# Differential attention with a routed feed-forward layer: the order of the maxima, the way of the shift, and who makes its parts

## What was changed

It has four parts. (1) In the plan, a maxima unit is taken ahead of all other streams when it is able, belongs to group 2 or a later one, and VectorE's planned work ends less than 800 ns ahead. (2) Twelve rounds of four matmuls whose result isn't used stand ahead of the first scores. (3) The shift of every group but the first goes through ring b, and ScalarE copies it to mT, in place of ring a and VectorE. (4) The two bf16 parts of the maxima of every group but the first are made by GpSimd, in place of VectorE.

```diff
@@ -39,6 +39,7 @@
 SHIFT_LAG = 6
 PIECE = 256
 LEAD, LAG = 0.3, 0.26
+SUPPLY = 800
 FAR = 1 << 40
 
 
@@ -221,12 +222,16 @@
 
     def before_vector(start):
 
-        nonlocal dve
+        nonlocal dve, pool
         if chain and start >= chain[0][0]:
             at, g, k = chain.pop(0)
             dve = max(dve, at) + 120
             dve_order.append(("chain", g, k))
-            if k < 2:
+            if g:
+                pool = max(pool, dve + 200) + 700
+                pool_order.append(("parts", g, None))
+                chained[g] = pool + 100
+            elif k < 2:
                 chain.insert(0, (dve + 150, g, k + 1))
             else:
                 chained[g] = dve + 150
@@ -256,7 +261,7 @@
         if kind == "max":
             return max(load_at.get(g, FAR), a_free[-NRING] + wake)
         if kind == "shift":
-            return max(chained[g] + wake, a_free[-NRING] + wake) if g in chained else FAR
+            return max(chained[g] + wake, b_free[-NRING_B] + wake if g else a_free[-NRING] + wake) if g in chained else FAR
         if kind == "score":
             t = g * NTILE + tile_of(what)
             if g not in shifted or t >= NSLOT and t - NSLOT not in slot_free:
@@ -303,6 +308,8 @@
             kind, g, what = "out", *outs.pop(0)[1:]
         else:
             name = min(able, key=lambda x: streams[x][head[x]][0] if head[x] < len(streams[x]) else FAR)
+            if "a" in able and streams["a"][head["a"]][1] == "max" and 1 < streams["a"][head["a"]][2] and dve < now + SUPPLY:
+                name = "a"
             _, kind, g, what = streams[name][head[name]]
             head[name] += 1
         now = soon
@@ -326,12 +333,20 @@
                         before_vector(FAR)
         elif kind == "shift":
             now += 60
-            dve = max(dve, now + fill) + 215
-            a_free.append(dve + 50)
-            dve_order.append((kind, g, what))
-            shifted[g] = dve + 4000
+            if g:
+                start = max(act, now + fill)
+                flush_copies(start)
+                act = max(act, start) + 240
+                b_free.append(act + 115)
+                act_order.append((kind, g, what))
+                shifted[g] = act + 4000
+            else:
+                dve = max(dve, now + fill) + 215
+                a_free.append(dve + 50)
+                dve_order.append((kind, g, what))
+                shifted[g] = dve + 4000
             if g == G - 1:
-                dve += 340 + 4600 + 3800 + 2400
+                dve = max(dve, now + fill) + 340 + 4600 + 3800 + 2400
                 dense_at["begin", 0] = dve + 100
         elif kind == "score":
             w, j = width(what), tile_of(what)
@@ -376,15 +391,17 @@
 
 
 PE_ORDER, DVE_ORDER, ACT_ORDER, POOL_ORDER = plan()
-A_PLACE, A_LAST, B_THROUGH, B_OUT = {}, {}, {}, {}
+A_LAST, B_SHIFT, B_THROUGH, B_OUT = {}, {}, {}, {}
 for k, (kind, g, what) in enumerate(x for x in DVE_ORDER if x[0] in ("max", "shift")):
     if kind == "shift":
-        A_PLACE["shift", g] = k
+        FIRST_SHIFT = k + 1
     else:
         A_LAST[g] = k
 for k, (kind, g, what) in enumerate(x for x in ACT_ORDER if x[0] != "copy"):
     if kind == "out":
         B_OUT[g] = k + 1
+    elif kind == "shift":
+        B_SHIFT[g] = k + 1
     else:
         B_THROUGH[g, tile_of(what)] = k + 1
 
@@ -688,7 +705,10 @@
 
             def shift(g):
 
-                sp.wait_ge(s_afree, A_PLACE["shift", g] + 1)
+                if g:
+                    sp.wait_ge(s_bfree, B_SHIFT[g])
+                else:
+                    sp.wait_ge(s_afree, FIRST_SHIFT)
                 for r in range(2):
                     sp.dma_start(a_b[ROWS + r:ROWS + r + 1, g % NBUF * nq:(g % NBUF + 1) * nq].rearrange("a (x q) -> a x q", q=P),
                                  mT[r * MAPS * NT:(r + 1) * MAPS * NT, :]).then_inc(s_shift, 16)
@@ -813,8 +833,18 @@
                                         in1=o_two[:, :, :, :], op=ALU.add).then_inc(s_ochain, 1)
 
             first_mask = True
+            def parts(g):
+
+                waited(s_mchain, 3 * g + 1)
+                nc.gpsimd.tensor_copy(m_part(0), m_neg[:, :].rearrange("p (h z) -> p h z", h=2)).then_inc(s_mchain, 1)
+                waited(s_mchain, 3 * g + 2)
+                nc.gpsimd.tensor_tensor(out=m_part(1), in0=m_neg[:, :].rearrange("p (h z) -> p h z", h=2), in1=m_part(0),
+                                        op=ALU.subtract).then_inc(s_mchain, 1)
+
             for kind, g, what in POOL_ORDER:
-                if kind == "mask":
+                if kind == "parts":
+                    parts(g)
+                elif kind == "mask":
                     slot = (g * NTILE + what) % NSLOT
                     waited(s_bfree, B_THROUGH[g, what])
                     nc.gpsimd.affine_select(out=probs[slot][:, 0:2, 0:P], in_=probs[slot][:, 0:2, 0:P], compare_op=ALU.is_ge,
@@ -899,6 +929,12 @@
                 nc.scalar.activation(o_tr[:, 4 * half:4 * half + 4, :, :].rearrange("p t c d -> p (t c d)"), ring_b[idx % NRING_B][:, :],
                                      ACT.Copy).then_inc(s_bfree, 1)
 
+            def copy_shift(g, idx):
+
+                act.wait_ge(s_shift, 32 * g)
+                act.wait_ge(s_bfill, COLS * (idx + 1))
+                nc.scalar.activation(mT[:, :], ring_b[idx % NRING_B][0:2 * MAPS * NT, 0:P], ACT.Copy).then_inc(s_bfree, 1)
+
             def score(g, unit, idx):
 
                 s, c0, c1, a, z = unit
@@ -923,6 +959,8 @@
                     continue
                 if kind == "out":
                     out_transposed(g, what, idx)
+                elif kind == "shift":
+                    copy_shift(g, idx)
                 else:
                     score(g, what, idx)
                 idx += 1
@@ -1041,10 +1079,8 @@
                     nc.vector.tensor_tensor(out=m_part(1), in0=m_neg[:, :].rearrange("p (h z) -> p h z", h=2), in1=m_part(0),
                                             op=ALU.subtract).then_inc(s_mchain, 1)
 
-            def copy_shift(g, idx):
-
-                if g:
-                    dve.wait_ge(s_shift, 32 * g)
+            def copy_first_shift(idx):
+
                 nc.vector.tensor_copy(mT[:, :], ring_a[idx % NRING][0:2 * MAPS * NT, 0:P]).then_inc(s_afree, 1)
 
             def invert_sums(g):
@@ -1065,7 +1101,7 @@
                 else:
                     dve.wait_ge(s_afill, COLS * (idx + 1))
                     if kind == "shift":
-                        copy_shift(g, idx)
+                        copy_first_shift(idx)
                     else:
                         take_max(g, what, idx % NRING).then_inc(s_afree, 1)
                         if g == 1 and what == MAX_ITEMS[1][12]:
@@ -1362,15 +1398,20 @@
             def shift_unit(g, idx):
 
                 pe.wait_ge(s_mchain, 3 * (g + 1))
-                pe.wait_ge(s_afree, idx - NRING + 1)
-                if g == 0:
+                if g:
+                    dst, filled = ring_b[idx % NRING_B], s_bfill
+                    pe.wait_ge(s_bfree, idx - NRING_B + 1)
+                    sums_in[idx % NRING_B] = [[True] * BANK for j in range(COLS)]
+                else:
+                    dst, filled = ring_a[idx % NRING], s_afill
+                    pe.wait_ge(s_afree, idx - NRING + 1)
                     pe.wait_ge(s_mirror, 32)
                 for h, unit_matrix in enumerate((identb, identb2)):
                     for r in range(2):
-                        last = nc.tensor.matmul(ring_a[idx % NRING][MAPS * NT * r:MAPS * NT * (r + 1), 0:P],
+                        last = nc.tensor.matmul(dst[MAPS * NT * r:MAPS * NT * (r + 1), 0:P],
                                                 m_parts[:, r, MAPS * NT * h:MAPS * NT * (h + 1)], unit_matrix[:, :],
                                                 start=h == 0, stop=h == 1)
-                        last.then_inc(s_afill, 1)
+                        last.then_inc(filled, 1)
 
             def score_unit(g, unit, idx):
 
@@ -1481,11 +1522,13 @@
                         pe.wait_ge(s_vcopy, TT)
                         keep_shape()
                 elif kind == "shift":
-                    shift_unit(g, a_idx)
-                    a_idx += 1
+                    shift_unit(g, b_idx if g else a_idx)
+                    a_idx, b_idx = (a_idx, b_idx + 1) if g else (a_idx + 1, b_idx)
                 elif kind == "score":
                     if b_idx == 0:
                         pe.wait_ge(s_vcopy, TT)
+                        for _ in range(12):
+                            keep_shape()
                     if what == score_units(0)[0]:
                         pe.wait_ge(s_shift, 32 * (g + 1))
                     score_unit(g, what, b_idx)
```

## The computation

```python
A1 = where(causal, einsum('bhnd,bhmd->bhnm', Q1, K1) * scaling, -inf)
A2 = where(causal, einsum('bhnd,bhmd->bhnm', Q2, K2) * scaling, -inf)
attn = softmax(A1) - lam * softmax(A2)
O = einsum('bhnm,bhmd->bhnd', attn, V)
O = O / sqrt(mean(O * O) + EPS) * rms_scale * (1 - LAMBDA_INIT)
x = layernorm(x + concat(O) @ Wo.T)
# router, capacity by top_k, then each token through its expert:
h = gelu(xt @ W1[e]) @ W2[e]
x = layernorm(x + gate * h)
```

## Where the time went without the edit

| | before |
|---|---|
| time, median of 3 runs | 600.09 us |
| profiled execution, its time | 598.43 us |
| its span | 596.7 us |
| TensorE busy in the span | 569.4 us (95%) |
| VectorE busy | 513.7 us (86%) |
| ScalarE busy | 410.7 us (69%) |
| GpSimd busy | 219.9 us (37%) |
| mean granted TensorE clock | 0.989 |

### Profiler output for the unedited kernel

One profiled execution on the slowest core, in us unless ns is written; L12 is line 12 of the kernel. 1 busy time (PEld: TensorE's weight loads), 2 busy tenths in 40 slices (PEclk: granted clock), 3 DMA queues, 4 the chain that ended last, 5 costly groups with the idle time before them and its releaser, 6 DMA issues.

```text
span 596.7 us, 23506 instructions
## 1 busy us (share of the span) xinstructions
PE 569.4 (95%) x9805; PEld 369.9 (62%) x9805; DVE 513.7 (86%) x1858; ACT 410.7 (69%) x818; POOL 219.9 (37%) x373
## 2 busy tenths in 40 slices
PE   9997999999999999999999999999889999999995
PEld 6453657665765657657576575765456464369994
DVE  5896999999999999999999999999867634779997
ACT  5864878879788797977979779797876757650000
POOL 4873153533544335453444534446434200000000
PEclk9988999999999999999999999999999999999998
DMA  5676720211202112021120211200000000000010
GB/s 163 183 261 214 217 83 5 82 49 37 83 5 82 46 40 83 5 83 41 46 82 5 82 34 53 83 4 4 3 1 3 1 1 0 2 0 2 19 37 19
DMA packets 18986, 33.44 MB, mean 56 GB/s; under 512 B 3888, under 2 KB 15024, under 8 KB 16720
## 3 DMA queue, kind: packets, MB, share of 16 engines
q1 hardware_dynamic: 18592, 31.75, 17.4%
q10 hardware_dynamic: 288, 0.20, 0.1%
HBM read 24.33 MB, written 7.34 MB: 53 GB/s over the span
## 4 chain that ended last, share of the span: by engine, by line
PE 69%; DVE 12%; ACT 8%; POOL 7%; issue 2%; DMA 2%; DVEq 0%; SPq 0%; POOLq 0%; ACTq 0%
PE bank L1419 20%; PE bank L1389 18%; PE bank L1356 15%; PE bank L1506 8%; ACT arena L915 6%; DVE o_all L1262 6%; PE bank L1400 2%; POOL o_all L774 2%; POOL arena L825 2%; POOL arena L769 2%; PE bank L1445 1%; POOL arena L820 1%; PE bank L1522 1%; DMA arena<-mT 1%; DVE o_all L1132 1%
## 5 line engine op out<-in xcount | busy, mean ns | idle before, releaser
L915 ACT ACTIVATE arena<-bank 128x512 f32<-128x512 f32 (+1 forms) x608 | 306.1, 597 | 62.2 <-PE bank L1389 58.0
L1356 PE MATMUL bank<-arena 72*32 72x512 bf16 (+15 forms) x3072 | 224.2, 316 | 1.6 <-DVE m_raw L1026 0.7
L1389 PE MATMUL bank<-arena 74*32 74x512 bf16 (+15 forms) x3072 | 220.1, 318 | 4.4 <-DMA arena<-mT 3.0
L1022 DVE CUSTOM_DVE_ANT_0 rest<-bank,causal 128x512 bf16<-128x512 f32 (+3 forms) x512 | 217.9, 484 | 5.4 <-PE bank L1356 4.9
L1419 PE MATMUL bank<-arena 128*32 128x256 f32 (+2 forms) x2304 | 180.9, 381 | 7.8 <-POOL arena L825 7.7
L1026 DVE TENSOR_REDUCE m_raw<-bank 128x1 f32<-128x512 f32 x256 | 164.6, 679 | 19.6 <-PE bank L1356 19.2
L1389 PEld LDWEIGHTS bank<-arena 74*32 74x32 bf16 x3072 | 91.0, 95 | 83.3 <-ACT arena L915 50.2
L820 POOL TENSOR_SCALAR_AFFINE_SELECT arena<-arena 128x256 f32<-128x256 f32 x128 | 54.5, 425 | 231.8 <-ACT arena L915 231.5
L1356 PEld LDWEIGHTS bank<-arena 72*32 72x32 bf16 x3072 | 94.1, 97 | 34.8 <-DVE m_raw L1026 5.3
L1419 PEld LDWEIGHTS bank<-arena 128*32 128x32 f32 x2304 | 80.6, 110 | 34.3 <-issue 14.0
L825 POOL TENSOR_TENSOR arena<-arena,cmp 128x256 int32<-128x256 int32 x128 | 93.8, 733 | 0.0
(11 more groups left out here) (148 smaller groups left out, 381.7 us busy)
## 6 DMA issues: line engine op xcount, KB each, us to landing
arena<-parts SPq DMA_DIRECT2D x90, 192.0 KB
parts<-arena SPq DMA_DIRECT2D x12, 384.0 KB, 6.3
arena<-first SPq DMA_DIRECT2D x12, 96.0 KB
parts<-arena SPq DMA_DIRECT2D x4, 288.0 KB, 4.4
w<-in_W SPq DMA_DIRECT2D x1, 1024.0 KB, 6.5
out<-o_all SPq DMA_DIRECT2D x3, 256.0 KB, 2.4
xT<-in_XT SPq DMA_DIRECT2D x2, 256.0 KB, 4.0
xT<-in_XT SPq DMA_DIRECT2D x1, 512.0 KB, 3.6
```

What stands on the lines that cost most here:

```text
L915: nc.scalar.activation(probs[tile % NSLOT][:, taken(c0, c1)[0], 0:z - a], ring_b[idx % NRING_B][:, 0:(c1 - c0) * (z - a)].rearrange("p (c ...
L1022: last = nc.vector.tensor_tensor_reduce(out=summed[:, slot, here], in0=src[:, here], in1=(causal2 if mirrored(c) else causal)[:, BANK - w: ...
L1356: last = nc.tensor.matmul(ring_a[idx % NRING][32 * j:32 * (j + 1), at:at + cols[j]], operand(q_op, first_q, g, ROWS, c, q0, q0 + 32), oper ...
L1389: last = nc.tensor.matmul(ring_b[idx % NRING_B][32 * j:32 * (j + 1), at + skip[j]:at + z - a], operand(k_op, first_k, g, SROWS, c, k0, k0 ...
```

## Expected

The prediction took TensorE and VectorE to bound the loop together. From 600.1 us it took 6 for the loop and 2 for the start, giving 592, set at 593 for the shift's longer way; 8 in 10 between 584 and 600.

## Timing with the edit

Change in run time: -1.4%.

The changed kernel takes 592.19 us (median of 4 runs, 590.74 to 593.88), against 600.13 us before (599.91 to 601.59). The ratio is 0.9864, with a 95% interval of 0.9832 to 0.9895. The profiled execution took 592.76 us, with a span of 591.0 us.

What follows compares the result with a forecast made beforehand.

Steps and rivals of the forecast that it cites:

- 0.63 us a group is taken off VectorE, and a third of what it gains arrives: 0.4 us a group, 6 us.: In the loop: three instructions leave VectorE; it needs 1.2 us less than 25.0 a group, a third arrives in 15 groups.
- The busy share of 96%: First third of the loop: VectorE works 23.9 us of a group's 25.0, so it and TensorE bound the loop together.
- Maxima first removes half of VectorE's wait.: In the loop: VectorE waits 1.05 us a group for products to take maxima from; about half goes, counted as 0.5 us.
- TensorE's own waits as almost none: In the loop: TensorE has almost no wait of its own, but its weight loads stand behind ScalarE for 35.9 us.
- The fill keeps the clock up, 2 us.: At the start, inside the wait for the shift's transfer: the clock stays up, about 2 of roughly 3 us come back.
- The way to the other side.: In 15 groups: TensorE stands at the shift or ScalarE starves, 0.25 us each more than saved, 604 us; slower 0.13.
- The forecast had put 1 us on this way.: In the sum: 592 us is taken as 593, for the longer way of the shift through GpSimd's queue.
- ScalarE did not starve either: Slower case in the loop: the shift's place in the scores' ring starves ScalarE; this or the shift stand gives 604 us.

## Afterwards

### Why the prediction was right in the time and wrong in the reason

The prediction was 593 us with a range of 584 to 600 us; the kernel took 592.19 us. Three of its steps missed, and that the number came out so close is luck: the loop gave a little more than was forecast, for another reason, and the start gave nothing.

**Main cause.** The change pays because TensorE's fixed order of work is a different one, in which ScalarE is not left so long without scores. Before, ScalarE stood 2.44 us in a group while TensorE made only maxima and products. The next mask on GpSimd then ended late, and a product waited 0.42 us for it. Over the kernel that wait was 7.7 us before and 2.7 us after, and a group went from 24.82 to 24.34 us. With the new order rule alone, and every operation on its old engine, the kernel took 591.3 to 594.5 us where the kernel before took 600.0. With the parts moved to GpSimd and the order kept, it took 601.2 against 600.8 us, and the 0.42 us wait and ScalarE's stand of 2.44 us stayed. In all five kernels with a new order whose traces can be read (the whole change, the change without one of its parts in three ways, and the order rule with the fill) the stand was 1.5 to 1.8 us, and the products' wait was gone from the loop or down to 0.4 us in all of it. The wait isn't the whole gain: in 14 groups TensorE's idle time fell from 6.2 to 3.1 us, of 6.8 us gained. The rest goes with weight loads that waited less for ScalarE (35.9 to 14.7 us from 100 to 400 us); this part was seen in the traces and not tested by itself.

**"0.63 us a group is taken off VectorE, and a third of what it gains arrives: 0.4 us a group, 6 us."** This step failed. The busy share of 96%, which is that of the first third of the loop (95% from 100 to 400 us), was read as a bound, but it was not one. With the order rule, the fill and all its work, VectorE ran at 97.9% and a group took 24.22 us. Moving the parts back to VectorE in the changed kernel gave 589.3 us, and moving the shift's copy back 592.5 us; their ratios to the kernel before (0.981 and 0.9847) have intervals that hold that of the whole change (0.9864). The 0.63 us was itself too large. It adds the durations of three instructions that overlap their neighbours on VectorE; from start to start they take 0.08, 0.10 and 0.20 us, 0.38 us together. The size forecast for the loop, 0.4 us in each of 15 groups, came out near the measured 0.48 us, but it was a fraction taken of the wrong sum.

**"Maxima first removes half of VectorE's wait."** Between 100 and 400 us the wait fell from 12.6 to 10.5 us, by a sixth. It did fall by half, to 6.2 us, where the order rule and the fill stood alone. But the change without the rule still had 11.1 us of it and took 589.6 us, so this wait isn't what the gain hangs on. The order did pay, but at another wait, the one from ScalarE over the mask to the product, which the prediction did not look for. It dismissed TensorE's own waits as almost none, yet a few tenths of a microsecond a group were a large part of what there was to gain.

**"The fill keeps the clock up, 2 us."** This failed. The fill ran and TensorE was busy from 49 to 52 us, but the first scores came at 53.8 us, where it was 51.9 us before, because the shift's transfers were issued at 47.3 and 48.6 us instead of 45.5 and 46.7 us. So TensorE stood for 1.27 us between the fill and the first scores, and the granted clock was 0.50 from 56 to 62 us all the same. Of the five profiled executions with the fill, two had a clock of 1.00 through this stretch and three fell to 0.50; both without it fell. The two that kept 1.00 are the two in which the first scores followed the fill without a stand. In the three that fell, the fill had ended before the shift's transfer landed, and TensorE had stood for 0.85, 1.27 and 1.59 us. Five executions don't prove that the stand is the cause. The rule with the fill and the rule alone have ratios of 0.9849 and 0.9848. A gain of a few tenths of a percent is not excluded, nor shown.

**The way to the other side.** It was feared that TensorE would stand at the shift, because the parts lie behind masks on GpSimd. It happened once, for 1.4 us, in the last group, when one small subtraction on GpSimd took 2.13 us. The forecast had put 1 us on this way. ScalarE did not starve either: from 100 to 400 us it was busy 259 us, where it was 249 before.

**Which measure of TensorE told it.** The Trainium skill, "Perfetto Trace Analysis", section "Identifying the Most-Contended Engine", calls matmul busy time a poor measure of how close TensorE is to its limit and points to its rate of work and the busy time of the weight loads. The traces here agree as far as they go. Between 100 and 400 us, TensorE's busy time rose by 1% (295.0 to 298.4 us), while that of its weight loads rose by 7% (190.1 to 203.3 us). The kernel with the lightened VectorE, which gained nothing, had 191.7 us, and the one with the order rule and the fill 200.5 us. It is a sign and no scale: 7% stands beside a loop that is 2% shorter. The Trainium skill, "Perfetto Trace Analysis", section "Optimization Strategy", says that a kernel whose busiest engine changes over time may gain by interleaving those stretches. The better orders do something of the kind within a group: the longest stretch of maxima and products without scores went from 7168 columns to 4736.

**What stays open.** That the order matters is shown; which of its moves matters is not. The plan's input changed many places at once, and the 0.42 us wait is the only loss that was followed from cause to end. No kernel was run that shortens only the stretch without scores. Moving the shift's copy while the order of TensorE stays was not tried; only the parts were. Whether the five kernels with a new order differ among themselves is not settled, as their intervals overlap; the whole change has the longest group of the five (24.34 us, or 24.24 without its one stand at a shift, with 24.02 to 24.22 in the others), so nothing here shows that all of its parts are needed.

### What to carry to other kernels

When a fixed order is made by a model of the engines, any edit to the model's inputs writes a new order. A change of load then has to be tested with the order held, and a change of order with the load held, before either is credited. A busy share of 95% is no proof of a bound: look for the small wait that returns in every round, and follow it back to the engine that stood idle before it. What an instruction costs its engine is read from its start to the next start, as durations can overlap.

### What the runs showed of the hardware

The granted clock after the start is not the same from one execution to the next. Five kernels have the same fill, and the same order on TensorE up to well behind the first scores. The clock was 1.00 from 52 to 74 us in two of them (the change without the order rule; the change with the shift back in ring a), 0.50 from about 56 to 62 us in the changed kernel and from 54 to 60 us with the parts back on VectorE, and 0.50 from 56 to 72 us with the order rule and the fill. In the last three TensorE had stood just before its first scores:

```profile
53.81 0.57 PE L1430 MATMUL bank<-arena 74*32 74x416 bf16 x8 [1.27 <-DMA arena<-mT]
```

```profile
51.74 0.57 PE L1426 MATMUL bank<-arena 74*32 74x416 bf16 x8 [0.85 <-DMA arena<-mT]
```

```profile
52.43 0.57 PE L1392 MATMUL bank<-arena 74*32 74x416 bf16 x8 [1.59 <-DMA arena<-mT]
```

Granted clocks of 1.00 and 0.50 are the levels 2.4 and 1.2 GHz. The Trainium skill, "TensorE: Matmul & The Clock Gate", section "What's actually happening", says that the number of matmuls at the low clock varies between executions of one kernel. The traces agree in kind, though each is of another kernel. Some microseconds of the spread between executions probably come from it: of the kernel with the order rule and the fill, the fastest execution (587.9 us) had a mean clock of 0.994 and the slowest (596.12 us) 0.980. The two between them (592.3 us at 0.981, 595.06 us at 0.986) do not follow that order, so it is not the only source.

One subtraction of 32 columns on GpSimd took 2.13 us, where the median of its 15 is 0.24 us, and the shift on TensorE waited for it. What caused it was not seen.

```profile
415.41 2.13 POOL L841 TENSOR_TENSOR m_parts<-m_neg,m_parts 128x32 bf16<-128x32 f32 x1 [0.18 <-POOL m_parts L839]
```

```profile
417.60 0.23 PE L1411 MATMUL bank<-identb,m_parts 128*32 128x128 bf16 x2 [1.37 <-POOL m_parts L841]
```

Small instructions on VectorE cost it less than they last. The three that were moved last 0.17, 0.18 and 0.28 us, and hold back the next start by 0.08, 0.10 and 0.20 us.
